# Mixer: two rows of taps per matmul for the B and C convolution, both image halves in different columns, and the skip term added by TensorE

### Which function is being tuned?

```python
zxbcdt = useq @ in_proj_w.T                 # z 384, x 384, B 32, C 32, dt 12
xBC = silu(depthwise_conv3x3(xBC) + conv_b) # over the 32 x 32 image
x, Bm, Cm = split(xBC)                      # 12 heads of 32; B and C 32 channels each
# in 8 chunks of 128 tokens:
att = (Cm @ Bm^T) * exp(dA_cs_i - dA_cs_j) * dt_j, causal
y = att @ x  +  Cm @ state * exp(dA_cs)
y = y + D[None, None, :, None] * x          # the skip term
y = layernorm(y) * norm_w + norm_b
out = (y * z) @ out_proj_w.T
```

### What does the change do?

The projected B and C channels are copied a second time, one row higher, into partitions 64 to 127, so that one matmul of 128 rows takes two rows of taps; with a third row of taps alone (zero weights for its partner) that is 6 matmuls for each half of the image instead of 9. The second half of the image is written to partitions 64 to 127 of PSUM, and the matmuls of the two halves alternate. Of them 4 instead of 5 are issued ahead of the cumulative sums. The SiLUs of B and C become four of 512 columns instead of two of 1024. The skip term is no longer added by VectorE; three matmuls of x with a diagonal matrix of D open the accumulation that attention times x goes on with. The tables for it are made during the attention of the first image.

```diff
-        diag = sb("diag", [64, 9, 64])
+        diag = sb("diag", [128, 9, 64])
+        diag_d = sb("diag_d", [128, ZT, 128])
...
+                if p.whole and hs == 20:
+                    pool.wait_ge(w_later, 32)
+                    for t in range(ZT):
+                        pool.tensor_scalar(diag_d[:, t, :], c_ident, v_d3[:, t:t + 1], 1.0, ALU.mult,
+                                           ALU.mult).then_inc(t_skip, 1)
...
+                if p.whole and hs == TABLES + 2:
+                    act.wait_ge(t_done, 12)
+                    nc.scalar.activation(diag[64:128, 0:3, :], diag[0:64, 6:9, :], ACT.Copy).then_inc(t_exp, 1)
...
+                    nc.vector.memset(diag[64:128, :, :], 0.0).then_inc(t_done, 1)
                     for tap in range(9):
-                        nc.vector.tensor_scalar(diag[:, tap, :], c_ident[0:64, 0:64], v_mcw[0:64, 3, tap:tap + 1],
+                        to = diag[0:64, (tap % 3, 6 + tap % 3, 3 + tap % 3)[tap // 3], :]
+                        nc.vector.tensor_scalar(to, c_ident[0:64, 0:64], v_mcw[0:64, 3, tap:tap + 1],
                                                 None, ALU.mult).then_inc(t_done, 1)
...
-        AHEAD = 5
+        AHEAD = 2
...
-            def conv_bc(taps):
-                for h, tap in taps:
-                    dy, dx = tap // 3, tap % 3
-                    mm = nc.tensor.matmul(ps[3][0:64, half(h)], diag[:, tap, :],
-                                          CPv[0:64, 3, dy + 16 * h:dy + 16 * h + 16, dx:dx + W],
-                                          start=(tap == 0), stop=(tap == 8))
+            def conv_bc(columns):
+                for i in columns:
+                    dy, dx = 2 * (i // 3), i % 3
+                    for h in range(2):
+                        mm = nc.tensor.matmul(ps[3][64 * h:64 * h + 64, half(h)], diag[:, i, :],
+                                              CPv[:, 3, dy + 16 * h:dy + 16 * h + 16, dx:dx + W],
+                                              start=(i == 0), stop=(i == 5))
...
-            taps = [(h, tap) for h in range(2) for tap in range(9)]
-            conv_bc(taps[:AHEAD])
+            pe.wait_ge(b_zs, 1)
+            conv_bc(range(AHEAD))
...
-            conv_bc(taps[AHEAD:]).then_inc(b_cp, 1)
+            conv_bc(range(AHEAD, 6)).then_inc(b_cp, 1)
...
+                if c >= 1:
+                    pe.wait_ge(b_yc, c)
+                for t in range(ZT):
+                    nc.tensor.matmul(ps[2][:, HALF + 128 * t:HALF + 128 * t + 128], diag_d[:, t, :],
+                                     XC[:, t, tokens(c)], start=(t == 0), stop=False)
                 pe.wait_ge(b_att, c + 1)
                 pe.wait_ge(b_xdt, c + 1)
-                if c >= 1:
-                    pe.wait_ge(b_yc, c)
                 for h in range(NH):
                     r = HP * (h % 4)
                     mm = nc.tensor.matmul(ps[2][r:r + HP, HALF + 128 * (h // 4):HALF + 128 * (h // 4) + 128],
                                           XDT[:, c % 2, HP * h:HP * h + HP], EX[:, c % 2, Q * h:Q * h + Q],
-                                          start=True, stop=True)
+                                          start=False, stop=(h >= NH - 4))
...
+                    if i == 3:
+                        nc.scalar.activation(CPv[64:128, i, 0:H, 1:1 + W], ps[p][0:64, :].rearrange(
+                            "p (h w) -> p h w", w=W), ACT.Copy).then_inc(b_zs, 1)
...
-                    nc.scalar.activation(Bn[0:32, :], ps[3][0:32, :], ACT.Silu, bias=v_mcb[0:32, 3:4]).then_inc(b_si, 1)
-                    nc.scalar.activation(Cn[0:32, :], ps[3][32:64, :], ACT.Silu, bias=v_mcbC[:]).then_inc(b_si, 1)
+                    for h in range(2):
+                        nc.scalar.activation(Bn[0:32, half(h)], ps[3][64 * h:64 * h + 32, half(h)], ACT.Silu,
+                                             bias=v_mcb[0:32, 3:4]).then_inc(b_si, 1)
+                        nc.scalar.activation(Cn[0:32, half(h)], ps[3][64 * h + 32:64 * h + 64, half(h)], ACT.Silu,
+                                             bias=v_mcbC[:]).then_inc(b_si, 1)
...
-                dve.wait_ge(b_yc, c + 1)
-                for t in range(ZT):
-                    y = Y[:, t, tokens(c)]
-                    ins = nc.vector.scalar_tensor_tensor(y, XC[:, t, tokens(c)], v_d3[:, t:t + 1], y, ALU.mult, ALU.add)
-                ins.then_inc(b_yx, 1)
```

More of the change, by code:

```diff
@@ L212, in build @@
         t_clear = sem("tables_cleared")
-        t_identb = sem("identity_rounded")
-        t_exp = sem("decay_rate_exponentials_ready")
+        t_exp = sem("tables_of_scalar_engine_ready")
         t_done = sem("tables_worked_out")
+        t_skip = sem("skip_diagonals_ready")
         g_stat = sem("group_stats_ready")
@@ L820, in front_pe @@
                 if p.whole and hs == 3:
-                    pe.wait_ge(t_clear, 2)
-                    pe.wait_ge(t_identb, 1)
+                    pe.wait_ge(t_clear, 3)
                     keep_clock(10, bank(4))
@@ L1000, in front_dve @@
                     dve.wait_ge(w_norm, 16)
-                    nc.vector.tensor_copy(c_identb[:], c_ident).then_inc(t_identb, 1)
+                    nc.vector.tensor_copy(c_identb[:], c_ident).then_inc(t_clear, 1)
                 if p.whole and hs == TABLES:
@@ L1238, in ahead @@
             if image == 0:
-                sp.wait_ge(t_done, 15)
+                sp.wait_ge(t_done, 16)
             states(sp, image, 0, p_b)
@@ L1615, in build @@
         b_zc = sem("mix_inproj_copied")
+        b_zs = sem("mix_inproj_copied_one_row_up")
         b_zh = sem("mix_z_half_psum_ready")
@@ L1643, in build @@
         b_pr = sem("mix_state_ready")
-        b_yx = sem("mix_skip_added")
         b_mu = sem("mix_mean_ready")
@@ L1686, in project @@
                     pe.wait_ge(b_zc, before[-1] + 1)
+                    if PROJ[before[-1]] == 3:
+                        pe.wait_ge(b_zs, 1)
                 for h in range(2):
@@ L1785, in mix_pe @@
             exponents(0)
-            pe.wait_ge(b_si, 5)
+            pe.wait_ge(b_si, 7)
             turn(0)
@@ L1833, in mix_pe @@
                     pe.wait_ge(b_zhc, NCH // 2)
-                    norm_sum(0, Y[:, :, half(0)], b_yx, NCH // 2, b_mu)
+                    norm_sum(0, Y[:, :, half(0)], b_yc, NCH // 2, b_mu)
                 if c == NCH // 2 + 1:
                     norm_sum(0, SQ, b_sq, 1, b_va)
-            norm_sum(1, Y[:, :, half(1)], b_yx, NCH, b_mu)
+            norm_sum(1, Y[:, :, half(1)], b_yc, NCH, b_mu)
             out_proj(0)
@@ L1846, in mix_act @@
                 act.wait_ge(f_out, 1)
-            act.wait_ge(b_z, 3)
+            act.wait_ge(b_z, 4)
             def projected(s):
@@ L1997, in mix_dve @@
             dve.wait_ge(b_da, 1)
-            dve.wait_ge(b_z, 4)
+            dve.wait_ge(b_z, 5)
             for sign in range(2):
@@ L2120, in mix_clear @@
             pool.memset(CPv[:, :, 1:1 + H, 0:PAD:PAD - 1], 0.0).then_inc(b_z, 1)
+            pool.memset(CPv[:, 3, H, 1:1 + W], 0.0).then_inc(b_z, 1)
             pool.memset(prev[0:32, 0, :], 0.0).then_inc(b_z, 1)
```

### What did one profiled run look like?

How to read it: one execution, slowest core, us unless ns; L and a number is a source line. 1 busy time by engine, 2 the same in 40 slices (tenths; PEclk the granted TensorE clock), 3 DMA queues, 4 the chain that set the end, 5 groups by cost and what they waited for, 6 DMA issues and landing times. The chain is left out here.

```text
span 1483.1 us, 11541 instructions; the slowest of 8 cores (1467.2 to 1483.1 us)
## 1 busy us (share of the span) xinstructions
PE 1113.1 (75%) x3563; PEld 344.7 (23%) x3563; DVE 1135.0 (77%) x1271; ACT 532.1 (36%) x747; POOL 706.0 (48%) x359
## 2 busy tenths in 40 slices
PE   5999999917899899688549797456556656579886
PEld 2333322301122122122214342011111111233341
DVE  1745672267899899999878675899999997859573
ACT  2223444344566554555101431233333333002330
POOL 1000000037888778775405530888888883007420
PEclk9899999968999999789679798799889989776797
DMA  5000000399676886754600000897897740000000
GB/s 154 1 1 8 8 12 11 80 250 246 158 173 149 209 189 164 173 141 123 223 0 1 0 1 0 213 254 185 192 239 169 169 115 1 0 1 0 0 1 21
DMA packets 45965, 149.71 MB, mean 101 GB/s; under 512 B 9104, under 2 KB 9104, under 8 KB 45776
## 3 DMA queue, kind: packets, MB, share of 16 engines
q1 hardware_dynamic: 40816, 145.96, 39.5%
q10 hardware_dynamic: 5088, 3.02, 0.9%
HBM read 128.93 MB, written 18.40 MB: 99 GB/s over the span
## 5 line engine op out<-in xcount | busy, mean ns | idle before, releaser
L1475 POOL TENSOR_TENSOR arena<-arena 128x1024 f32<-128x1024 f32 x192 | 446.0, 2355 | 95.2 <-POOLq L2149 44.6
L1174 PE MATMUL ps<-arena,later_pack 128*32 128x512 f32 x768 | 351.6, 642 | 150.5 <-DVE arena L1405 98.9
L1391 DVE TENSOR_TENSOR_SCAN ps<-ps,arena 128x512 f32<-128x512 f32 (+1 forms) x224 | 361.8, 1621 | 26.3 <-ACT ps L1321 20.9
L1321 ACT ACTIVATE ps<-arena,later_pack 128x512 f32<-128x512 f32 (+1 forms) x288 | 234.5, 831 | 347.9 <-DVE arena L1405 285.2
L1405 DVE TENSOR_TENSOR arena<-ps,arena 128x512 f32<-128x512 f32 (+1 forms) x224 | 187.2, 863 | 0.0
L1034 DVE TENSOR_REDUCE arena<-ps 128x1 bf16<-128x512 f32 x192 | 120.8, 687 | 81.9 <-PE ps L721 81.1
L1174 PEld LDWEIGHTS ps<-arena,later_pack 128*32 128x32 f32 x768 | 70.5, 115 | 426.6 <-issue 391.5
L754 PE MATMUL ps<-arena 64*128 64x512 f32 x384 | 120.1, 657 | 46.9 <-ACT arena L944 24.9
L944 ACT ACTIVATE arena<-ps 128x512 f32<-128x512 f32 x192 | 103.8, 593 | 132.0 <-PE ps L754 120.5
L1491 POOL TENSOR_TENSOR arena<-arena 128x1024 f32<-128x1024 f32 x40 | 94.0, 2351 | 62.8 <-DVE arena L1391 59.7
L666 POOL TENSOR_TENSOR XN<-XN,X 128x512 f32<-128x512 f32 (+1 forms) x8 | 10.1, 1266 | 221.8 <-DMA X<-softmax_denominators 221.7
(11 more groups left out here) (184 smaller groups left out, 1304.3 us busy)
## 6 DMA issues: line engine op xcount, KB each, us to landing
arena<-scan_dt SPq DMA_DIRECT2D x96, 512.0 KB, 5.9
arena<-scan_dtu SPq DMA_DIRECT2D x96, 512.0 KB, 7.6
arena<-scan_bc SPq DMA_DIRECT2D x32, 512.0 KB, 10.4
scan_dt<-arena SPq DMA_DIRECT2D x8, 512.0 KB, 7.2
scan_dtu<-arena SPq DMA_DIRECT2D x8, 512.0 KB, 10.8
scan_dt<-arena SPq DMA_DIRECT2D x8, 256.0 KB
scan_dtu<-arena SPq DMA_DIRECT2D x8, 256.0 KB, 11.1
XN<-arena SPq DMA_DIRECT2D x24, 64.0 KB, 2.4
```

Source lines behind the costliest of these rows:

```text
L1174: mm = nc.tensor.matmul(ps[3][32 * q:32 * q + 32, HALF * h:HALF * h + HALF], sel_y[:, r, :], step[:, i % NBUF, HALF * h:HALF * h + HALF], ...
L1321: nc.scalar.activation(decay_place(i, p, last), dt_slots[i // 2 % dt_ring][:, cols], ACT.Exp, scale=v_na[:, at:at + 1]).then_inc(m_da, 1)
L1391: nc.vector.tensor_tensor_scan(h, rate[:, way], h_in[:, o], first if p else 0.0, ALU.mult, ALU.add).then_inc(m_h, 1)
L1475: pool.tensor_tensor(step[:, i % NBUF, :], du_slots[i // 2 % du_ring], Bb[2 * (k // 2) + f], ALU.mult).then_inc(m_bu, 1)
```

### How fast was the old version?

| | before |
|---|---|
| median of the runs | 1485.59 us (1481.48 to 1490.18) |
| the profiled execution, its own time | 1484.91 us |
| its span (slowest core; the cores lie between 1467.2 and 1483.1) | 1483.1 us |
| busy: PE, DVE, ACT, POOL | 1113.1, 1135.0, 532.1, 706.0 us |
| granted TensorE clock, mean of this core | 0.876 |
| mixer convolution on PE (L1712), both images | 72 instructions, 42.8 us |
| skip term on DVE (L2101), both images | 48 instructions |

### What was predicted before the run?

The prediction took TensorE to set the loop's pace and VectorE to become last before it in the second image. Losses of 2 x 2.1 us less 4.0 us gave +0.2 us, no change: 1485.5 us, range 1478 to 1491.

### Did it help?

The kernel needs nearly the same time, 0.49% less.

The changed kernel takes 1479.18 us (median of 9 runs, 1475.7 to 1488.44) against 1486.15 us (median of 9, 1481.48 to 1492.78): a ratio of 0.9951, with a 95% interval from 0.9933 to 0.9968, so 5 to 10 us less. Medians are of all executions, while ratios leave out those in which some cores ran at a visibly lower clock than the rest, so a ratio can differ a little from the quotient of two medians. The profiled execution took 1477.34 us, its span is 1475.5 us, and the cores lie between 1465.3 and 1475.5.

A forecast was written before the change was run, and what follows sets the result against it.

The forecast's parts named there:

- The sum: Both images: 2 x 2.1 us lost in loop and tail, less 4.0 us from the convolution, +0.2 us: no change.
- The terms of the chunks: Loop, per image: 0.9 to 1.5 us lost in chunk 0, 0.25 in each of three, about 3.3 in all.
- that of the end of the loop: Norm's sums no longer wait 1.42 us for the last skip addition; 1.2 us of it counts as gain per image.
- that of the tail: No separate gain named after the norm's sums; loop and tail together lose about 2.1 us an image.
- the convolution's gain: Ahead of the chunk loop: nothing in the first image, 4.0 us saved in the second, at 1.2 GHz.
- TensorE, not VectorE, sets the pace: Chunk loop: TensorE runs almost without gaps, so taking the skip term from VectorE saves nothing; its 6 instructions cost 0.93 us.
- a chunk without slack: One chunk of the loop in each image, where the skip term on TensorE was to cost about 1 us.
- The strongest way to the other side: Clock lifted in chunk 0, both convolutions at half clock: 2 x (4.0 + 1.2) us less; faster by over 0.5% had 0.13.

### Why the prediction held its range and missed the cause

The prediction gave 1485.5 us as the likeliest and 1478 to 1491 as the range, and forecast no change. The time is 1479.18 us, inside the range near its lower end, with a ratio of 0.9951 [0.9933, 0.9968] that lies on the bound between no change and faster by 0.5%. The sum missed by 7 us. That the range held is luck: for the two mixers of a core the sum had +0.2 us, and the traces show -9.2 (means of 8 cores). The terms of the chunks missed by 8.2 us, that of the end of the loop by 2.0 and that of the tail by 1.2; the convolution's gain, counted 2.0 us too high, went against these.

Here a chunk is timed from one group of transposes to the next, as TensorE starts them; the last stretch of the loop runs from the last transposes to the first sums of the last layer norm, and the tail from there to the last addition.

**The main cause.** Moving the skip term off VectorE shortened the chunk loop, above all its last stretch. With the skip term moved and the old convolution kept, the loop fell from 70.7 and 71.5 us to 68.7 and 68.1 (means of 8 cores, first and second image), and the mixers of a core by 5.5 us. With VectorE's three instructions put back beside TensorE's, writing a tile nobody reads, and the norm waiting for them again, the loop took 73.0 and 72.4 us, the mixers 10.0 us more than in the changed kernel, and the gain was gone (ratio 0.9996 to the kernel before). After the whole change the loop of an image is 3.0 us shorter. The last stretch gives 2.0 of them: there the norm's sums had waited for VectorE's last skip addition, and the VectorE work ahead of it had a skip term in it as well. Chunks 1 to 4 give 1.15: about 0.5 because TensorE's transposes no longer wait for the attention multiply, ahead of which VectorE's skip instructions stood, and the rest because no such chunk ran partly at half clock any more. Chunk 0 takes back 0.14.

**The step that failed: "TensorE, not VectorE, sets the pace" in the loop, so that the skip term "saves nothing there" and costs TensorE about 3.3 us an image.** Chunks 0 to 5, up to the last transposes, together became 1.0 us shorter an image, where the prediction had them about 3.1 longer. The profile before held the two pieces that contradict it. In the kernel before, in one chunk, VectorE's timeline, then GpSimd's, then TensorE's were:

```profile
859.47 1.65 DVE L2101 SCALAR_TENSOR_TENSOR arena<-arena,later_pack 128x128 f32<-128x128 f32 x3
861.05 1.74 DVE L2040 TENSOR_TENSOR arena<-arena,ps 128x1536 f32<-128x1536 f32 x1
```

```profile
857.70 2.75 POOL L1933 TENSOR_TENSOR arena<-arena,later_pack 88x1536 bf16<-88x1536 bf16 x1
```

```profile
862.64 0.34 PE L1799 MATMUL ps<-arena,c_selhead 88*128 88x128 bf16 x3
862.94 0.52 PE L1739 MATMUL ps<-norm_pack,arena 128*128 128x128 f32 x3
```

The attention (`L2040`) ends at 862.79, and the transposes (`L1739`) start 0.15 us later. They would have started 0.18 us after `L1799`, at 862.82, had TensorE been alone; so 0.12 us of wait is hidden where the profile shows none. Two engines arrived almost together, and the prediction took the one without visible idle time as the only limit. The loop's matmuls had two slacks and the prediction counted one: 0.68 us ahead of the z matmuls, and up to 0.3 us ahead of the transposes. Against them stood 0.83 us busy, 0.76 us from start to start, where it had put 0.93, which is the busy time of the six instructions it took as its measure. At full clock chunks 1 to 3 thus went from 7.66-7.9 us to 7.59, instead of growing by 0.25 us, and chunk 4 from 8.28 to 8.26; in none of the four is there the 1 us that the prediction had added for a chunk without slack. In the first image chunk 0 grew from 9.59 us by 0.1 to 0.5 us, where it had put 0.9 to 1.5. When the skip term was left out on both engines, chunks 1 to 4 kept their time and the wait of 0.67 us for ScalarE's copy of z returned: in these chunks the new matmuls lie in that gap and cost nothing. In chunk 0 and the last stretch they do cost: without them the loop was 0.8 us shorter an image.

**The end of the loop: right in kind, too small.** The prediction had the last sums gain 1.2 of the 1.42 us that they waited for the skip addition, less 0.2 in the last chunks, 1.0 us in all. From the last transposes to these sums it took 14.77 us before and 12.5 or 13.15 after: 1.6 to 2.3 us less. In the kernel before, TensorE's last state matmul and then VectorE's work behind it were:

```profile
901.14 1.46 PE L1821 MATMUL ps<-arena 128*32 128x384 f32 x2 [4.19 <-issue]
```

```profile
902.64 0.55 DVE L2096 TENSOR_TENSOR arena<-ps,arena 32x384 f32<-32x384 f32 x1 [1.11 <-PE ps L1821]
903.12 0.85 DVE L2101 SCALAR_TENSOR_TENSOR arena<-arena,later_pack 128x128 f32<-128x128 f32 x3
```

The sums began at 904.02, 2.88 us after that matmul began. They now begin 1.39 us after it at the same clock, 1.5 us less, and the matmul itself comes 0.1 us sooner after the last transposes. That makes 1.6 us. With no skip term on either engine that matmul comes 0.8 us sooner, so the new matmuls take back 0.7 there, where the prediction had 0.2. The larger gain, 2.3 us, is of the 9 mixers of 16 in which the last state matmul ran at full clock (0.81 us instead of 1.46).

**A term that was missing: the clock in the loop.** Before, 9 of 16 mixers had one of the chunks 1 to 4 0.7 us or more too long, with matmuls at 1.2 GHz in it; after, none of 16. The loop was 71.1 us on average where a mixer without such a chunk took 70.2, so 0.9 us an image, some 0.2 of it in chunk 0. The tail's 1.2 us a core, which the prediction had at nothing, are of the same kind: its first sums took 4.6 to 5.5 us before and 4.5 to 4.8 after. It was not that the new matmuls fill TensorE's time: without them, and without VectorE's instructions, none of 16 mixers had such a chunk either. In the six kernels that were profiled, 16 mixers each, such chunks came in 18 of the 48 mixers where VectorE still did its skip instructions, and in none of the 48 where it did not. The 18 were 9, 2 and 7, so their number varies widely between kernels, or between executions; with one profile of each this is not parted. What exactly in that rhythm lets the clock fall was not tried and stays open.

**The convolution: right for a mixer, wrong for the kernel.** The prediction said that in the first image the shorter convolution gives nothing, because ScalarE's last SiLU waits for VectorE, and that in the second, at 1.2 GHz, it gives 4.0 us. The time from the first projection matmul to the loop's first transposes went from 63.5 to 59.6 us (3.9) where the old convolution ran at half clock and stayed at 59.6 elsewhere. But only 4 of 8 cores were in that case in the second image (6 of 8 when only the skip term was moved), so the lead of the two mixers fell by 2.0 us a core on average, and with the new convolution alone the mixers save 2.6 us a core. The prediction read one core.

**The strongest way to the other side** was that the extra matmuls lift the clock in chunk 0, so that the loss in the loop vanishes, and that both convolutions ran at half clock: about 1475 us. The loss did vanish, but not by chunk 0, which grew; and no convolution of a first image had run at half clock.

### What carries over to other kernels?

An engine that shows no idle time is not yet the only limit: compare the end of each input with the start of what waits for it, chunk by chunk, and ask which of them would have to move. Work added to a full-looking engine is charged against the sum of its small waits in the round; here 0.76 us of matmuls cost nothing in a round of 7.6 us, while 0.85 to 1.9 us taken from the other engine shortened it by some 0.2 us. The price of an instruction in such a round is the time from its start to the next start, not its busy time. Look at the end of a loop by itself: here it held two thirds of the loop's gain. Before an expected gain from a clock that fell is put into the sum, count on how many of the cores it fell: here on 4 of 8.

### What did the runs show of the hardware?

**VectorE's instruction waits for GpSimd's.** The three skip instructions take 0.85 us when GpSimd is idle, and more the longer its broadcast multiply still runs, up to 1.88 us. In the chunk shown above, of the kernel before, that multiply (`L1933`) ends at 860.45, and the three, which started at 859.47, end 0.67 us later, at 861.12; of single ones the shortest took 0.33 us and the longest 1.36. The multiply of attention, which has one input in PSUM, takes 1.73 to 1.75 us throughout, with GpSimd busy or not. The Trainium skill, "SBUF — State Buffer", section "Who interferes with whom", says that a VectorE instruction with two SBUF inputs contends for a shared port, as an exclusive lock, with a GpSimd instruction that reads SBUF; the trace agrees: the first is held until GpSimd is done, and the others run at their own speed.

**Two halves of the columns overlap.** In the changed kernel 8 tap instructions took 1.94 us, 0.24 us each, where 26 of the old ones, of 512 columns like them, took 11.37 us at full clock, 0.44 us each. The Trainium skill, "TensorE: Matmul & The Clock Gate", section "Part 3: Packing small matmuls — row/col tiling", says that matmuls in different column tiles run at the same time; the trace agrees by these times, and so do the 16 late ones, at 3.65 to 4.43 us over the 16 mixers. Here this was of no use to the time, by an estimate: with 14 us instead of 4.2 (16 instructions at the 0.86 us that an old one took at half clock) and the four SiLUs of 0.7 us behind them, the B and C channels would have been ready at about 834 us in the first image of the slowest core, and ScalarE's last SiLU, which waited for VectorE, started at 837.63.

**A fully busy TensorE stayed at half clock.** In the second image of the kernel before, core 1, TensorE was busy through all of this window, with tap matmuls of 64 rows and 64 columns for most of it. In the view, (x) is the number of instructions and PEclk the granted clock.

```profile
core 1: us, PE busy (x) PEld busy (x) DVE busy (x) ACT busy (x) POOL busy (x), PEclk, DMA share, GB/s
1349.00:1372.00 23.00, 23.00 (x34) 7.07 (x32) 20.77 (x20) 5.32 (x5) 14.28 (x9) 0.50 0.00 1
```

The 26 late ones took 22.45 us in 4 of 8 second images of this kernel, and 11.4 to 11.9 us, at full clock throughout or but for their start, in all first images and the other second ones. The new ones, 128 rows and both column halves, took 4.2 to 4.3 us in both images of the slowest core. Whether that is their shape or their short time was not tried.
